# A mixture-of-experts block on one core: tokens routed batch by batch inside attention instead of in a stage of their own

**Trace summary.** How to read it: one execution, slowest core, us unless ns; L and a number is a source line. 1 busy time by engine, 2 the same in 40 slices (tenths; PEclk the granted TensorE clock), 3 DMA queues, 4 the chain that set the end, 5 groups by cost and what they waited for, 6 DMA issues and landing times. The chain is left out here.

```text
span 1420.3 us, 29510 instructions
## 1 busy us (share of the span) xinstructions
PE 1270.0 (89%) x8588; PEld 1056.7 (74%) x8588; DVE 808.9 (57%) x2229; ACT 847.6 (60%) x2166; POOL 695.3 (49%) x706
## 2 busy tenths in 40 slices
PE   6965999999999999999999997524999999999990
PEld 3644777777777777777777775424999999999990
DVE  5672555555555454555555553345777777777753
ACT  4563766666666666656666663404666666666653
POOL 4626776767676767676767671071222222222210
PEclk9987999999999999999999998656999999999995
DMA  9913111110111110111010100245676776666624
GB/s 281 292 55 111 39 46 38 37 52 30 41 34 52 30 47 27 52 30 52 22 52 30 37 23 24 66 160 192 206 209 208 211 208 210 211 210 208 210 51 126
DMA packets 131621, 149.88 MB, mean 106 GB/s; under 512 B 7936, under 2 KB 118016, under 8 KB 131584
## 3 DMA queue, kind: packets, MB, share of 16 engines
q1 hardware_dynamic: 123424, 139.18, 31.0%
q0 software_dynamic: 8160, 10.26, 4.2%
HBM read 117.27 MB, written 32.15 MB: 105 GB/s over the span
## 5 line engine op out<-in xcount | busy, mean ns | idle before, releaser
L1126 DVE CUSTOM_DVE_ANT_0 ps<-ps,causal 128x256 f32<-128x256 f32 (+3 forms) x512 | 246.8, 510 | 217.3 <-PE ps L910 209.5
L997 ACT ACTIVATE probs<-ps,shift 128x256 f32<-128x256 f32 (+3 forms) x512 | 266.7, 528 | 136.3 <-DVE shift L1126 128.9
L1568 PE MATMUL ps<-rowsT_high,w_high 128*128 128x256 f32 x736 | 210.3, 286 | 4.5 <-DVE w_low L1690 4.5
L1568 PE MATMUL ps<-rowsT_high,w_low 128*128 128x256 f32 x736 | 208.1, 283 | 0.0
L1568 PE MATMUL ps<-rowsT_low,w_high 128*128 128x256 f32 x736 | 207.7, 282 | 0.0
L1670 POOL DMA_INDIRECT sum_rows<-result,token x46 | 71.8, 1561 | 275.5 <-ACT result L1630 268.5
L909 PE MATMUL ps<-k_high,q_parts 128*128 128x256 f32 (+3 forms) x512 | 182.5, 370 | 4.7 <-POOL q_parts L1075 4.7
L932 PE MATMUL ps<-ident,probs 128*128 128x128 f32 x1280 | 181.6, 276 | 1.0 <-ACT probs L997 0.7
L1690 DVE TENSOR_TENSOR w_low<-w_raw,w_high 128x512 fp32r<-128x512 f32 x276 | 180.5, 683 | 0.0
L942 PE MATMUL ps<-probsT,v 128*64 128x256 f32 x1280 | 166.9, 389 | 0.9 <-DVE probsT L1143 0.5
L932 PEld LDWEIGHTS ps<-ident,probs 128*128 128x128 f32 x1280 | 144.3, 141 | 27.4 <-issue 18.9
(11 more groups left out here) (188 smaller groups left out, 2696.2 us busy)
## 6 DMA issues: line engine op xcount, KB each, us to landing
w_raw<-in_w SPq DMA_DIRECT2D x69, 1024.0 KB, 5.0
slot_rows<-zeros SPq DMA_DIRECT2D x10, 1677.0 KB, 19.0
scales<-row_scales SPq DMA_DIRECT2D x128, 128.0 KB, 3.1
wq_raw<-in_wq SPq DMA_DIRECT2D x32, 256.0 KB, 2.6
rows<-slot_rows SPq DMA_DIRECT2D x23, 258.0 KB, 4.5
wkv_raw<-in_wkv SPq DMA_DIRECT2D x16, 256.0 KB, 2.7
x<-in_x SPq DMA_DIRECT2D x4, 512.0 KB, 6.6
wo<-in_wo SPq DMA_DIRECT2D x1, 2048.0 KB, 9.8
```

The costliest lines, as they stand in the source:

```text
L997: act.activation(probs[:, u % 2, h, 0:n], ps[:, SCORES + h, 0:n], ACT.Exp, bias=shift[:, u % 2, h:h + 1], scale=-1.0, accum_out=total[:, p ...
L1126: dve.tensor_tensor_reduce(bank, bank, causal[:, S - n:S], -float(HD) ** -0.5, -NEG, ALU.add, ALU.min, shift[:, u % 2, h:h + 1]).then_inc( ...
L1568: last = pe.matmul(ps[:, UP + m % 4, at:at + BLK], parts[x][a][:, par, c, m * P:(m + 1) * P], rowsT[b][:, par, c * BLK:(c + 1) * BLK], sta ...
```

**Starting point.**

| what | value |
|---|---|
| median of three runs | 1421.93 us (1420.78 to 1426.76) |
| profiled execution | 1422.13 us, span 1420.3 us, mean granted TensorE clock 0.945 |
| busy: PE, PEld, DVE, ACT, POOL | 1270.0, 1056.7, 808.9, 847.6, 695.3 us |
| 600 to 800 us (attention), busy of 200 us | PE 198.29, DVE 104.69, ACT 128.00, POOL 142.58; granted clock 1.00 |
| 895 to 980 us (routing, start of the experts), granted clock | 0.50 throughout |
| L1670 POOL DMA_INDIRECT, `experts` | x46, mean 1561 ns |
| L1331 POOL DMA_INDIRECT, `route` | x32, mean 975 ns |
| L1126 DVE, masked row maximum, 128x256 f32 and three other widths | x512, mean 510 ns |

**Task.**

```python
h = x + attention(rmsnorm(x, ln1_w), wq, wk, wv, wo)
t = rmsnorm(h, ln2_w).reshape(-1, 256)
probs = softmax(t @ gate_w)                      # 8 experts
topw, topi = top_k(probs, 2); topw = topw / sum(topw)
combine = zeros((2048, 8)).at[arange(2048)[:, None], topi].add(topw)
up = einsum('th,ehf->etf', t, w1)                # f = 1024
gated = relu(up) * einsum('th,ehf->etf', t, w3)
out = einsum('eth,te->th', einsum('etf,efh->eth', gated, w2), combine)
result = h + out
```

**Modification.**

`attention` is unrolled over its 16 pairs. With batch b in work (b = 1, 2, 3), batch b-1 is routed: in the batch's second pair VectorE makes 4 x (1 + 8) row products (squares and logits) one at a time behind its steps of the agenda, and `z` is stored; in the third pair it does the norm by integer start and three Newton steps, softmax, top-2, ranks (two matmuls before unit 7) and slots; in the fourth pair GpSimd issues the eight indirect DMAs between its splits. The last batch is routed after the last rows, with transposes and logits on TensorE; `route` is left with its eight indirect DMAs, the store of the last batch's `z`, and the table of blocks. In `experts` the first weights are split in the order w1, w3 by quarters, the rows behind the first quarter, then w2. Of the diff, `choose` (softmax, top-2, as in `route` before) and declarations are left out.

```diff
         def over_pairs(eng, pair):
-            pair(0)
-            with eng.Fori(1, ALL - 1) as i:
-                pair(eng.snap(i))
-            pair(ALL - 1)
+            for t in range(ALL):
+                pair(t, t // PAIRS, t % PAIRS)
+        def routes(b):
+            return b > 0
...
+            def store_z(t, b):
+                sp.wait_ge(rows_added, t * UNITS - UNITS)
+                sp.dma_start(dram["sum_rows"][bass.ds((b - 1) * TS * P, TS * P)].rearrange("(t p) d -> p t d", p=P),
+                             keep["z"][:, bass.ds((b - 1) * TS, TS), :]).then_inc(keep["z_stored"], 16)
+            def pair_of(t, b, k):
+                pair(t)
+                if k == 1 and routes(b):
+                    store_z(t, b)
...
+            def rank(b, bank):
+                pe.wait_ge(member_ready, b)
+                flat = member[:].rearrange("p t e -> p (t e)")
+                pe.matmul(ps[:, bank, BEFORE:BEFORE + TS * E], before[:], flat, start=True, stop=True)
+                pe.matmul(ps[:, bank, TOTAL:TOTAL + TS * E], ones[:], flat, start=True, stop=True).then_inc(counted, 1)
+            def turn_z(u):
+                pe.wait_ge(rows_added, (ALL - 1) * UNITS + u + 1)
+                for c in range(DC):
+                    last = pe.transpose(ps[:, SCORES + u, c * P:(c + 1) * P],
+                                        keep["z"][:, (B - 1) * TS + WIDTH[u] - 1, c * P:(c + 1) * P], ident[:])
+                last.then_inc(z_turned, 1)
+            def make_logits(u):
+                pe.wait_ge(zT_taken, u + 1)
+                at = (WIDTH[u] - 1) * E
+                for c in range(DC):
+                    last = pe.matmul(ps[:, PROJ, at:at + E], scales[:, u // 2, u % 2, c * P:(c + 1) * P], gate[:, c, :],
+                                     start=(c == 0), stop=(c == DC - 1))
+                last.then_inc(logits_in_psum, 1)
...
+            def unit(t, b, k, o):
                 par, u = o // UNITS, o % UNITS
+                if routes(b) and (k, o) == (2, 7):
+                    pe.wait_ge(proj_taken, t * len(PROJECTIONS) + projected("v") + 1)
+                    rank(b, PROJ)
...
+                        if routes(b) and (k, o) == (2, 7):
+                            pe.wait_ge(ranks_taken, b)
...
-            over_pairs(pe, lambda t: [unit(t, o) for o in range(2 * UNITS)])
+            pe.wait_ge(ones_set, 1)
+            over_pairs(pe, lambda t, b, k: [unit(t, b, k, o) for o in range(2 * UNITS)])
+            pe.wait_ge(exp_done, 32 * ALL)
             pe.wait_ge(inverse_taken, 2 * ALL)
             pe.wait_ge(rows_added, (ALL - 1) * UNITS)
-            for u in range(UNITS):
-                if u:
-                    pe.wait_ge(rows_added, (ALL - 1) * UNITS + u)
-                rows(ALL, u)
+            pe.wait_ge(gate_scaled, 2)
+            rows(ALL, 0, SCORES + 0)
+            rows(ALL, 1, SCORES + 1)
+            turn_z(0)
+            rows(ALL, 2, SCORES + 2)
+            turn_z(1)
+            make_logits(0)
+            rows(ALL, 3, SCORES + 3)
+            turn_z(2)
+            make_logits(1)
+            turn_z(3)
+            make_logits(2)
+            make_logits(3)
+            pe.wait_ge(mixed_taken, 8 * ALL)
+            rank(B, MIX)
...
+            def exponential_of_logits(b):
+                act.wait_ge(shifted, b)
+                act.activation(odds[:], odds[:], ACT.Exp).then_inc(odds_ready, 1)
+            def copy_rows(b):
+                act.wait_ge(rows_ready, b)
+                act.copy(t_rows[:, :, 1, 0:D], t_rows[:, :, 0, 0:D]).then_inc(rows_copied, 1)
...
+                if routes(b) and (k, o) == (2, 2):
+                    exponential_of_logits(b)
+                if routes(b) and (k, o) == (2, 4):
+                    copy_rows(b)
...
+            def set_tokens(b):
+                pool.wait_ge(routing_loaded, 16 * 8)
+                ids = token_ids[:, bass.ds((b - 1) * TS, TS)]
+                pool.tensor_copy(t_rows[:, :, :, D], ids.unsqueeze(2).to_broadcast([P, TS, TOPK])).then_inc(tokens_set, 1)
+                pool.wait_ge(tokens_set, b)
+            def scatter(b):
+                pool.wait_ge(tokens_set, b)
+                pool.wait_ge(rows_copied, b)
+                pool.wait_ge(slots_ready, b)
+                for i in range(TS):
+                    for c in range(TOPK):
+                        pool.indirect_dma_start(dram["slot_rows"], bass.IndirectOffsetOnAxis(slots[:, c, i:i + 1], 0),
+                                                t_rows[:, i, c, :], None).then_inc(scattered, 16)
+                pool.wait_ge(scattered, b * (16 * TS * TOPK))
+                pool.sem_inc(rows_free, 1)
+            def pair(t, b, k):
+                if routes(b) and k == 2:
+                    set_tokens(b)
                 split_k(t, 1, 1)
                 split_q(t, 1, 0, 4)
                 if not is_first(t):
                     scale(t - 1, 1)
                 split_q(t, 1, 1, 7)
+                if routes(b) and k == 3:
+                    scatter(b)
...
+            links = [0]
+            def link(ins):
+                links[0] += 1
+                ins.then_inc(route_step, 1)
+                dve.wait_ge(route_step, links[0])
...
+            def square_rows(b, i):
+                link(dve.tensor_tensor_reduce(junk[:], tile_of(b, i), tile_of(b, i), 1.0, 0.0, ALU.mult, ALU.add, square_sum[:, i:i + 1]))
...
+            def weigh_rows(t, b):
+                dve.wait_ge(rows_added, t * UNITS - UNITS)
+                for i in range(TS):
+                    square_rows(b, i)
+                    yield
+                    for e in range(E):
+                        link(dve.tensor_tensor_reduce(junk[:], tile_of(b, i), gate_rows[:, e, :], 1.0, 0.0, ALU.mult, ALU.add,
+                                                      logits[:, i, e:e + 1]))
+                        yield
+            def soften(b):
+                scale = scale_bits[:].bitcast(F32)
+                link(dve.tensor_scalar(mean_square[:], square_sum[:], 1.0 / D, EPS, ALU.mult, ALU.add))
+                yield
...
+                for _ in range(3):
+                    link(dve.tensor_tensor(newton[:], scale, scale, ALU.mult))
+                    yield
+                    link(dve.scalar_tensor_tensor(newton[:], newton[:], -0.5, mean_square[:], ALU.mult, ALU.mult))
+                    yield
+                    link(dve.scalar_tensor_tensor(scale, newton[:], 1.5, scale, ALU.add, ALU.mult))
+                    yield
...
+                dve.wait_ge(rows_free, b)
+                for i in range(TS):
+                    last = dve.scalar_tensor_tensor(t_rows[:, i, 0, 0:D], tile_of(b, i), scale[:, i:i + 1], ln2[:], ALU.mult, ALU.mult)
+                    if i < TS - 1:
+                        yield
+                last.then_inc(rows_ready, 1)
+                yield
...
+            def take_ranks(b, bank):
+                dve.wait_ge(counted, b)
+                dve.tensor_copy(ranks[:], ps[:, bank, 0:2 * TS * E]).then_inc(ranks_taken, 1)
+            def place(b):
+                dve.wait_ge(ranks_taken, b)
+                for i in range(TS):
+                    link(dve.tensor_tensor(count[:, i + 1, :], count[:, i, :], ranks[:, TOTAL + i * E:TOTAL + (i + 1) * E], ALU.add))
+                    yield
+                link(dve.tensor_tensor(slot[:], count[:, 0:TS, :],
+                                       ranks[:, BEFORE:BEFORE + TS * E].rearrange("p (t e) -> p t e", e=E), ALU.add))
+                yield
...
+                dve.tensor_copy(slots[:], slot_k[:]).then_inc(slots_ready, 1)
+                yield
...
+                    if what in ("score", "turn", "rows"):
+                        next(work, None)
+            def pair(t, b, k):
+                if isinstance(t, int) and t == 1:
+                    work = scale_gate()
+                elif routes(b) and k == 1:
+                    work = weigh_rows(t, b)
+                else:
+                    work = iter(())
+                for o in range(2 * UNITS):
+                    if routes(b) and k == 2 and o in (0, 3, 7):
+                        finish(work)
+                        if o == 7:
+                            take_ranks(b, PROJ)
+                        work = soften(b) if o == 0 else choose(b) if o == 3 else place(b)
+                    unit(t, o, work)
+                finish(work)
 
             for h in range(GR):
                 largest(0, 0, h)
-            over_pairs(dve, lambda t: [unit(t, o) for o in range(2 * UNITS)])
+            over_pairs(dve, pair)
             for u in range(UNITS):
-                add_rows(ALL, u)
+                add_rows(ALL, u, SCORES + u)
+                dve.wait_ge(rows_added, (ALL - 1) * UNITS + u + 1)
+                square_rows(B, WIDTH[u] - 1)
+            dve.wait_ge(logits_in_psum, TS)
+            link(dve.tensor_copy(logits[:].rearrange("p t e -> p (t e)"), ps[:, PROJ, 0:TS * E]))
+            finish(soften(B))
```

(192 more changed lines are left out.)

209 lines of the change are left out of this document (27 added, 182 removed).

**Predicted.** It took a serial stretch to bound the kernel between attention and the experts, and TensorE to bound attention. The terms gave 1422 - 52 + 42 = 1412 us, 8 times in 10 between 1391 and 1431.

**After the run.** Slower: a run takes 3.1% more time than it did.

| | before | after |
|---|---|---|
| median | 1422.43 us (four runs, 1420.78 to 1426.76) | 1467.15 us (four runs, 1465.29 to 1468.53) |
| span of the profiled execution | 1420.3 us | 1466.6 us |
| busy: PE, DVE | 1270.0, 808.9 us | 1289.2, 910.0 us |
| mean granted TensorE clock | 0.945 | 0.936 |

The change makes the kernel slower by 3.1%: the ratio is 1.0309, 95% interval 1.0281 to 1.0336.

The account below looks back on a forecast made before the run.

Parts of the forecast that it names:

- The route's serial stretch: Between attention and the experts: with only the last batch left to route there, the stretch shortens, a gain of 52 us.
- Splitting w1 and w3 first: At the start of the experts: splitting these weights before w2 takes about 3 us off, counted within the 52 us gain.
- The scatters hold back the projection of k: In attention: GpSimd's eight scatters delay the wkv split, 14.5 us in two pairs, 29 us, plus 4 us of clock.
- The third scatter: In attention's last pair: the third routed batch's scatters delay no projection, since that pair projects nothing.
- the rank's wait for v and the 36 row products of each batch: In attention: queued between score maxima on a half-free VectorE, they cost 3 us a batch, 9 us.
- The strongest way to end slower: In attention: products 27 us, two scatter gaps of 17, clock 4, ranks 6: 71 against 52, 1441 us; slower by over 0.5%: 0.18.

**Why the prediction was wrong.**

The main cause of the measured outcome: VectorE's new operations have both operands in SBUF, and one that starts while a GpSimd operation runs is held until that one ends; the maxima and transposed scores behind it in VectorE's queue come late, TensorE waits, and its clock falls. In two kernels that leave out the real products, have 96 others right ahead of maxima, and differ in one operand of these alone, the one with both operands in SBUF took 1467.40 us and the one that reads one of them from PSUM 1436.26. The scatters inside attention are the second cause: without them the kernel took 1447.40 us in place of 1467.15.

Attention works through 16 pairs of key heads, four a batch. Each of the three batches that are routed inside it has its row products made in the next batch's second pair, the small steps in the third and the scatters in the fourth. Attention grew by 96 us, the serial stretch behind it shrank by 52.7, and the rest grew by 2.7. The growth of a pair is its length, from one GpSimd multiplication to the same one of the next pair, less that of before.

- **The route's serial stretch shrinks by 52 us: right.** From the first row matmul to the first expert matmul 47.9 us in place of 100.6, 52.7 less. The slots were forecast 24.3 us after the start of the last rows and were written after 23.7; the last scatter issue was forecast after 33.8, and came after 33.6.
- **Splitting w1 and w3 first takes about 3 us off: right, but given back.** From the transposes of the rows to the first matmul 2.5 us in place of 5.6. The granted clock then stayed at 0.50, the lower level of 1.2 GHz, for some 5.5 us of matmuls where before it rose after about 3.1. The whole rest took 2.7 us longer. 2.4 us more at half the clock are about 1.2 us by estimate, and TensorE waited 0.7 us once for `gatedT_low`, which it did not before; what made the rest is open.
- **The scatters hold back the projection of k, two gaps of 14.5 us and 4 us of clock, 33 in all: right mechanism, size about double.** Without the scatters the fourth pairs are 16.7 us shorter and the kernel 19.8. TensorE waited 6.7 us in the first gap and 13.0 in both, not 12 or more in each. The hold itself was as forecast, about 13 us: the weights were ready 15.4 us after the end of GpSimd's query split in place of 2.5. But the forecast read the trace before wrongly: it put the start of the projection near 618.5, 1.2 us after the weights were ready at 617.28, and it stands at 621.62, 4.3 us after (the row below). Those 4.3 us of TensorE's other work take up a third of the hold; in the kernel after, it reached the projection another 2 us later, 8.8 us after the query split (which ended at 499.21) where it had been 6.8. A scatter kept its 1.27 us spacing; with the 1561 ns of those among the experts the hold would have been longer. The third scatter, in the last pair, cost nothing, as forecast.

```profile
621.62 0.48 PE L896 MATMUL ps<-hT_high,wkv_high 128*128 x1
```

- **The step that failed: "the rank's wait for v and the 36 row products of each batch, queued between score maxima on a half-free VectorE, cost 3 us a batch, 9".** The second and third pairs alone grew by 45.4 and 23.6 us, with some 11 more in the fourth that are not the scatters'. The step took VectorE's idle share as room for the products and left out that GpSimd could hold them. The mean product took 631 ns against a median of 421. The small steps of the third pair were priced at nothing beyond the rank, and in each batch two operations on 128x32 elements, of 0.19 us by themselves, were held to 2.2 us. With the products left out the kernel took 1431.81 us; with GpSimd's longest operation cut into quarters, and all of VectorE's work left, 1446.15.
- **The strongest way to end slower was on the right side and still too low.** It had the products delay TensorE by half their time, 27 us, beside two scatter gaps of 17 us, and ended at 1441. The products cost 38.9 us of the second pairs (the kernel without them was 35 us faster), and the scatters about half of the 34.

The trace of before had the warning. GpSimd was busy 142.58 of 200 us in attention, and VectorE's frequent operations there (maxima, copies, row sums) take an operand from PSUM. The row sums, which read `z` in SBUF and the other operand in PSUM (duration in ns: min, median, max), before:

```profile
L1133 DVE TENSOR_TENSOR z<-z,ps x64: 420/421/423, 191.3 to 890.3; 128x256 f32 x56, 128x256 f32<-128x256 f32 x8
```

and the products, with both operands in SBUF, after:

```profile
L1327 DVE CUSTOM_DVE_ANT_0 junk<-z,gate_rows x96: 361/421/1507, 365.2 to 850.4; 128x256 f32<-128x256 f32 x96
```

The engine had room, but for another kind of operation than the one that was added.

The Trainium skill, page "SBUF — State Buffer", section "SBUF: two separate sides", calls the port pair that VectorE shares with GpSimd "an **exclusive lock**, not a bandwidth split", taken also by a VectorE operation with two SBUF inputs against a GpSimd operation that reads SBUF; the later one waits for the whole of the earlier. The traces agree: the 128x32 operation started 0.23 us after GpSimd's multiplication and ended 0.05 us after it, and a product with one operand in PSUM kept its 0.42 us beside the same multiplication.

The product's own wait is a smaller part. VectorE waited for the end of each product before it took up the next maximum; with that wait moved to just ahead of the next product the kernel took 1453.13 us, 14 less. These shares do not add up: 31 us for the operand and 14 for the wait are more than all the products cost. What the two changes give together was not tried.

Of the clock: it was granted at 1.00 through attention before (130 to 865 us). After, over the second and third pair of the first routed batch (columns as in windows: busy us and count of each engine, granted clock, DMA share, GB/s):

```profile
364.00:462.00 98.00, 85.12 (x482) 62.95 (x482) 73.09 (x245) 49.71 (x145) 53.96 (x54) 0.91 0.14 41
```

Part of the time was thus at the lower of its two levels (1.2 GHz where 2.4 is full), which lengthens what the waits began. How much can be read from the stretch of attention that the routing touches, up to GpSimd's last multiplication, before:

```profile
361.00:874.76 513.76, 504.95 (x3250) 387.51 (x3250) 269.11 (x895) 326.09 (x970) 348.77 (x335) 1.00 0.13 38
```

and after:

```profile
361.00:971.11 610.11, 544.20 (x3265) 409.85 (x3263) 381.84 (x1272) 332.20 (x978) 375.02 (x363) 0.94 0.14 41
```

TensorE was idle for 8.8 us before and 65.9 after, 57 more, and busy 39 us longer with nearly the same work. A granted clock of 0.94 over 610 us means, by estimate, some 73 us at the lower level, which can have added about half of that, 37 us. So of the 96 us some 57 are waits, and most of the other 39 fit the clock that fell with them. No run separates the two by experiment, as the kernels with fewer waits also had less time at the lower level.

**What to carry to other kernels.**

Idle time on an engine's row is room for operations like those that already fill the row. Before placing work with two SBUF operands on VectorE beside a busy GpSimd, look at GpSimd's longest operation: that, and not the new work's own length, is what each can be delayed by, and a tiny step pays as much as a large one (0.19 us became 2.2 here). Keep one operand in PSUM (31 us here), cut GpSimd's long operations (21 us here), or put the work where GpSimd is idle; and keep waits for its end out of the way of the next critical operation.

**What the runs showed of the hardware.**

- A 128x32 VectorE operation of 0.19 us took 2.16 and 2.19 us beside a GpSimd multiplication of 2.34 us. The profile counts the hold as the operation's own busy time, not as idle time, so the view of waits shows no wait of VectorE for GpSimd: it shows only in a mean above the median (631 to 421 ns, and 746 to 516 where the products stood ahead of the maxima).
- A product that starts while a GpSimd operation runs ends 0.28 us after that operation (36 of 38 in the changed kernel). The other two started within 2 ns of a GpSimd operation; they kept 414 ns and the GpSimd operation took 1542 ns in place of 1280. With one operand in PSUM, 82 of 96 products overlapped a GpSimd operation and took 421 ns all the same.
- Cutting GpSimd's multiplication into four (2.8 us in place of 2.34) lengthened each of its 32 multiplications by some 0.45 us and shortened the kernel by 21.
- When its wait for the experts' rows was over, TensorE had its clock raised at about 981 us before, 3.1 us after the first matmul (977.87), and at about 1027 after, 5.5 us behind it (1021.51). Windows of 1.5 us, before:

```profile
980.50:982.00 1.50, 1.50 (x13) 1.50 (x12) 1.44 (x3) 0.00 (x0) 0.00 (x0) 0.85 1.04 423
```

and after:

```profile
1026.00:1027.50 1.50, 1.50 (x10) 1.50 (x10) 1.47 (x3) 0.46 (x1) 0.00 (x0) 0.65 0.67 270
```
